# A recommender tower on eight cores: the mask as a 65th field of G, no GpSimd sums, and layer 2's first half in two blocks

### What does this kernel compute?

```python
e = stack([tbl_f[ids[:, f]] for f in range(64)], axis=1)        # (512, 64, 16)
h = x = e
for W in (W0, W1, W2):                                          # each h: (512, 128, 16)
    h = einsum('bid,bjd,ijn->bnd', x, h, W.reshape(64, Fi, 128))
    outs.append(h)
z = concatenate(outs, axis=1).sum(-1)                           # (512, 384)
h = maximum(concatenate([z, dense_ctx], 1) @ W_top1 + b_top1, 0)
h = maximum(h @ W_top2 + b_top2, 0)
y = h @ W_top3
```

### Which lines change?

- The block-diagonal matrices and G get a 65th field that holds the mask (its low part is zero), so G's last field is the sum of h1; the mask matmul and its copies go.
- No quad is a Q any more: they become V or P, one in tile 7 a D. Two D quads become V in each of tiles 2, 3, 4 and 6; in tile 7 one becomes V and one P. Tile 7 gets a DMA-added sum of its own and a second fold.
- Layer 2's fields 0 to 31 of the first 32 samples run in one block at slot 123 and fields 32 to 63 after the last quad, in place of elevens at slots 122 to 127. The G product of tile 6 moves from slot 123 to slot 124.
- Two of the 17 weight tiles of layer 0 are summed later: tile 0 contracts them as two matmuls each, and VectorE adds them at slot 6. Some steps of group 2 start up to two slots earlier, and one low part of W1 is made at slot 16 in place of 14.

The core of the diff (semaphores' declarations and renamed counts are left out):

```diff
@@ -74,12 +75,12 @@
...
     "FPDPDPDPPDPVDPVD",
-    "FDPDPVPDPDPDPDPD",
-    "FDPDPVPDPDPDPDPD",
-    "FDPDPVPDPDPDPDPD",
-    "FDPDPVPDPDPDQDQD",
-    "FDPDPDQDPDQDQDDD",
-    "FQDQDQVDQQVDDDDD",
+    "FDPDPVPDPVPDPVPD",
+    "FDPDPVPDPVPDPVPD",
+    "FDPDPVPDPVPDPVPD",
+    "FDPDPVPDPDPDVDVD",
+    "FDPDPVPDPDPDVDVD",
+    "FPDPDPVPVDVVDDDD",
 ]
...
@@ -93,12 +94,12 @@
...
 HIGH_AT = [-1, 0, 1, 3, 4, 6, 8, 9]
-LOW_AT = [1, 3, 14, 18, 20, 7, 9, 11]
+LOW_AT = [1, 3, 16, 18, 20, 7, 9, 11]
 HIGH_ORDER = sorted(range(CHUNKS), key=lambda c: HIGH_AT[c])
...
 BASE_AT = [None, 2, 11]
-W0_SUM_AT = 8
+W0_SUM_AT, W0_SUM_SLOT = 10, 6
...
@@ -111,7 +112,7 @@
...
 STEPS = NT0 + L0_LAG
-HEAD = [None, 4, -1, 5, 0]
+HEAD = [None, 4, -3, 5, 0]
 TAIL = [None, 5, 5, 5, 5]
...
@@ -121,19 +122,18 @@
...
 HALVES_SLOT = [None] + [GROUPS[g][0] * QUADS - HALVES for g in range(1, NG)]
-XT_AT = [None, 3, -1, 5, 0]
+XT_AT = [None, 3, -2, 5, 0]
 XT_SLOT = [None] + [GROUPS[g - 1][0] * QUADS + XT_AT[g] for g in range(1, NG)]
...
 H1_SLOT = [10] * (TILES - 1) + [8]
-G_SLOT = [15] * (TILES - 1) + [11]
+G_SLOT = [15] * (TILES - 1) + [12]
 BD_SLOT = [12] * (TILES - 2) + [2, 2]
...
 NARROW = SLOTS - 2
-L2_FROM = 122
-L2_STEP = 11
+L2_AT = 123
 L2_SECOND = F // 2
...
@@ -162,13 +162,11 @@
...
 ACT_INDEX = {k: e for e, k in enumerate(ACT_QUADS)}
-SECOND = [t * QUADS + ROLES[t].index("P") if "P" in ROLES[t] else None for t in range(TILES)]
+SECOND = [t * QUADS + ROLES[t].index("P") for t in range(TILES)]
 POOL_QUADS = [k for k in range(SLOTS) if ROLE[k] == "P" and k not in SECOND]
-CHAIN = {k: 1 if k // QUADS == TILES - 2 else sum(m // QUADS == k // QUADS and m < k for m in POOL_QUADS) % 2 for k in POOL_QUADS}
+CHAIN = {k: sum(m // QUADS == k // QUADS and m < k for m in POOL_QUADS) % 2 ^ (k // QUADS == TILES - 1) for k in POOL_QUADS}
 CHAIN_INDEX = {k: sum(m < k and CHAIN[m] == CHAIN[k] for m in POOL_QUADS) for k in POOL_QUADS}
-SUM_QUADS = [k for k in range(SLOTS) if ROLE[k] == "Q"]
-SUM_INDEX = {k: e for e, k in enumerate(SUM_QUADS)}
-TMP_QUADS = [k for k in range(SLOTS) if ROLE[k] in "PVQ" and k not in SECOND]
+TMP_QUADS = [k for k in range(SLOTS) if ROLE[k] in "PV" and k not in SECOND]
 TMP_INDEX = {k: e for e, k in enumerate(TMP_QUADS)}
...
@@ -233,7 +223,7 @@
...
         w2_sb = sb("w2_sb", [P, F, N])
-        gbuf = sb("gbuf", [P, F, S])
+        gbuf = sb("gbuf", [P, FG, S])
         z = sb("z", [P, ZBUFS, WIDE])
...
@@ -241,8 +231,8 @@
...
         xs_lo = sb("xs_lo", [P, TILES, F], F32R)
-        bd_hi = sb("bd_hi", [P, 2, TS // 2, F], F32R)
-        bd_lo = sb("bd_lo", [P, 2, TS // 2, F], F32R)
+        bd_hi = sb("bd_hi", [P, 2, TS // 2, FG], F32R)
+        bd_lo = sb("bd_lo", [P, 2, TS // 2, FG], F32R)
         acc_d = sb("acc_d", [P, 2, QUAD * N])
...
@@ -336,17 +323,18 @@
...
         W0_PARTS = [(1, 6), (6, 11), (11, NT0 - 1)]
+        W0_SUMS = [(0, 1, 6), (1, 6, 11), (2, 13, NT0 - 1), (2, 11, 13)]
         l0acc, xt, xt0 = l0bank[:, 0:WIDE], l0bank[:, WIDE:], yq[:, YBANKS - 1, 0:F]
...
         select_a, select_b = select[:, 0, :], select[:, 1, :]
-        g_halves = [gx[:, 0:TS // 2 * F], small[:, 512 - TS // 2 * F:]]
+        g_halves = [gx[:, 0:TS // 2 * FG], small[:, 512 - TS // 2 * FG:]]
         l2_out = [l0bank[:, 0:N], l0bank[:, N:2 * N]]
-        g_last = [yq[:, bank, 0:TS // 2 * F] for bank in G_LAST_BANK]
+        g_last = [yq[:, bank, 0:TS // 2 * FG] for bank in G_LAST_BANK]
+        h1sum = gbuf[:, F, :]
         lin1_out = [gx[:, 0:S]] + [yq[:, bank, 0:S] for bank in LIN1_BANK[1:]]
         h2_out, lin2_out, y_out_bank = l0bank[:, 2 * N:2 * N + S], small[:, 512 - P:], yq[0:1, G_LAST_BANK[1], 0:S]
-        sum_last = yq[:, G_LAST_BANK[0], 512 - TS:]
         dense_rows = [slice(m * BLOCK, m * BLOCK + D) for m in range(H1 // P)]
...
@@ -431,8 +419,8 @@
...
                 if c == 0:
-                    sp.dma_start(mask_sb[:], mask).then_inc(masks_in, 16)
-                    sp.dma_start(half_mask[:], mask2).then_inc(masks_in, 16)
+                    sp.dma_start(half_mask[0:F, :], mask[0:F, 0:TS // 2]).then_inc(masks_in, 16)
+                    sp.dma_start(half_mask[F:P, :], mask2[F:P, :]).then_inc(masks_in, 16)
...
@@ -483,10 +471,10 @@
...
                 if t >= 2:
-                    pool.wait_ge(g_ready, t - 1)
+                    pool.wait_ge(g_ready, 2 * (t - 1))
                 pool.wait_ge(xs_lo_ready, g + 1)
                 for out, in_ in ((bd_hi, xs_hi), (bd_lo, xs_lo)):
-                    nc.gpsimd.tensor_tensor(out[:, t % 2], in_[:, t:t + 1, :].bitcast(F32).to_broadcast([P, TS // 2, F]),
+                    nc.gpsimd.tensor_tensor(out[:, t % 2, :, 0:F], in_[:, t:t + 1, :].bitcast(F32).to_broadcast([P, TS // 2, F]),
                                             half_mask[:].unsqueeze(2).to_broadcast([P, TS // 2, F]), ALU.mult).then_inc(bd_ready, 1)
...
@@ -498,15 +486,6 @@
...
                                     ).then_inc(pool_add[chain], 16)
-            def pool_sum_quad(k):
-                acc = acc_p[:, k // QUADS % 2, 0, :]
-                pool.wait_ge(act_quad, ACT_INDEX[k] + 1)
-                pool.wait_ge(pool_add[0], 16 * adds_by(k // QUADS + 1, 0))
-                if SUM_INDEX[k] > 0:
-                    pool.wait_ge(pool_sum, SUM_INDEX[k])
-                nc.gpsimd.tensor_tensor(acc, acc, tmp[:, TMP_INDEX[k] % TMPS, :], ALU.add).then_inc(pool_sum, 1)
...
@@ -519,6 +498,9 @@
...
             pool.wait_ge(masks_in, 16 * 2)
+            for out, op in ((bd_hi, ALU.mult), (bd_lo, ALU.subtract)):
+                both = half_mask[:].unsqueeze(1).to_broadcast([P, 2, TS // 2])
+                nc.gpsimd.tensor_tensor(out[:, :, :, F], both, both, op).then_inc(bd_ready, 1)
             for s in range(SLOTS):
...
@@ -645,9 +623,6 @@
...
                     rows_out(1, base1_act)
-                if s == BASE_AT[2]:
-                    act.wait_ge(z_ready, DVE_Z[1])
-                    rows_out(2, base2_act)
                 if ROLE[s] != "D":
...
@@ -657,16 +632,17 @@
...
                         high(g)
+                if s == BASE_AT[2]:
+                    act.wait_ge(z_ready, DVE_Z[1])
+                    rows_out(2, base2_act)
                 if s == (TILES - 1) * QUADS + G_SLOT[TILES - 1] + 1:
                     g_out(TILES - 2)
-                    copy(h1sum[:, 0:S - TS], small[:, 0:S - TS], h1sum_part)
...
             copy(h2part[:, 0, :], l2_out[0], h2part_ready)
-            act.wait_ge(g_ready, TILES)
+            act.wait_ge(g_ready, 2 * TILES)
             g_out_last(0, L2_SECOND)
-            g_out_last(L2_SECOND, F)
-            copy(h1sum[:, S - TS:], sum_last, h2sum_ready)
+            g_out_last(L2_SECOND, FG)
             act.wait_ge(l2_ready, 2)
...
@@ -676,10 +652,10 @@
...
         def _(dve):
-            def w0_add(part):
-                a, b = W0_PARTS[part]
+            def w0_add(e):
+                part, a, b = W0_SUMS[e]
                 dve.wait_ge(w0_in[part], 32)
-                nc.vector.tensor_tensor(w0[:, a:b, :], w0[:, a:b, :], w0b_sb[:, a - 1:b - 1, :], ALU.add).then_inc(w0_sum[part], 1)
+                nc.vector.tensor_tensor(w0[:, a:b, :], w0[:, a:b, :], w0b_sb[:, a - 1:b - 1, :], ALU.add).then_inc(w0_sum[e], 1)
...
@@ -743,8 +719,8 @@
...
                     return
-                if k == NARROW - 1:
-                    dve.wait_ge(fold, 4 * t + 2)
+                if NARROW - 2 <= k < NARROW:
+                    dve.wait_ge(fold, 4 * t + 3 - (NARROW - k))
                 if k == FIRST_D[t]:
...
@@ -792,24 +766,28 @@
...
-                        dve.wait_ge(g_ready, t - 1)
+                        dve.wait_ge(g_ready, 2 * (t - 1))
                     nc.vector.tensor_tensor(h1[:, t % 2, :], acc[:, 0:N], acc[:, N:2 * N], ALU.add).then_inc(fold, 1)
...
                 acc = acc_d[:, t % 2, :]
-                if step == 0:
-                    dve.wait_ge(acc_half, 2 * accs_through(NARROW - 2))
-                    dve.wait_ge(pool_sum, len(SUM_QUADS))
-                    nc.vector.tensor_tensor(acc, acc, acc_p[:, t % 2, 0, :], ALU.add).then_inc(fold, 2)
-                elif step == 1:
+                if step < 2:
+                    chain = step
+                    dve.wait_ge(acc_half, 2 * accs_through(NARROW - 3 + step))
+                    dve.wait_ge(act_quad, ACT_INDEX[SECOND[t]] + 1)
+                    dve.wait_ge(pool_add[chain], 16 * adds_by(TILES, chain))
+                    if step == 1:
+                        dve.wait_ge(fold, 4 * t + 1)
+                    nc.vector.tensor_tensor(acc, acc, acc_p[:, t % 2, chain, :], ALU.add).then_inc(fold, 1)
+                elif step == 2:
                     dve.wait_ge(fold, 4 * t + 2)
...
                     dve.wait_ge(acc_half, 2 * accs_by(TILES))
-                    dve.wait_ge(g_ready, t - 1)
+                    dve.wait_ge(g_ready, 2 * (t - 1))
```

(88 more changed lines are left out.)

### What did one profiled run look like?

The page is one execution under the profiler, slowest core; times in us unless marked ns, Lnnn a source line. Parts: engine busy times, 40 slices in busy tenths (PEclk is TensorE's granted clock), DMA queues, the critical chain, the costliest instruction groups (busy, mean ns, idle before and its releaser), DMA issues.

```text
span 174.3 us, 3299 instructions; the slowest of 8 cores (171.3 to 174.3 us)
## 1 busy us (share of the span) xinstructions
PE 162.0 (93%) x967; PEld 121.9 (70%) x967; DVE 137.5 (79%) x442; ACT 103.3 (59%) x354; POOL 96.3 (55%) x105
## 2 busy tenths in 40 slices
PE   6938999989499899999999999999999999989994
PEld 3417843757388587787888788878878867756893
DVE  1037688793999969999988999999785999988502
ACT  2031179986823468983776698657587939950201
POOL 3781088889866347689933614353439771980000
PEclk9995799999999999999999999999999999999999
DMA  4888996266334869398588985896685458000000
GB/s 66 247 201 243 273 271 193 43 100 113 64 64 74 147 132 200 83 184 162 127 166 156 190 176 114 170 171 132 118 175 115 88 96 295 2 2 4 0 4 4
DMA packets 16086, 22.50 MB, mean 129 GB/s; under 512 B 3075, under 2 KB 9028, under 8 KB 16068
## 3 DMA queue, kind: packets, MB, share of 16 engines
q0 software_dynamic: 6208, 9.70, 33.9%
q1 hardware_dynamic: 9860, 12.58, 26.1%
HBM read 12.31 MB, written 0.00 MB: 71 GB/s over the span
## 4 chain that ended last, share of the span: by engine, by line
PE 72%; DVE 13%; issue 5%; DMA 4%; ACT 3%; POOL 2%; DVEq 0%; ACTq 0%
PE l0bank L918 16%; PE yq L959 14%; PE yq L960 13%; PE yq L961 13%; PE l0bank L966 4%; DVE acc_d L762 4%; PE yq L956 4%; DMA raw<-tables_dram,idx 3%; PE gx L997 2%; POOL raw L472 2%; DVE z L395 2%; DVE w_lo L687 1%; PE small L999 1%; DMA ids_sb<-ids_dram 1%; ACT acc_p L585 1%
## 5 line engine op out<-in xcount | busy, mean ns | idle before, releaser
L585 ACT ACTIVATE tmp<-yq,xs 128x128 f32<-128x128 f32 x224 | 63.2, 405 | 21.5 <-PE yq L961 18.1
L762 DVE SCALAR_TENSOR_TENSOR acc_d<-yq,xs,acc_d 128x128 f32<-128x128 f32 x188 | 52.2, 340 | 4.9 <-PE yq L961 3.8
L959 PE MATMUL yq<-w_hi,h_hi 128*128 128x512 f32 x117 | 55.9, 478 | 0.0
L499 POOL DMA_DIRECT2D acc_p<-tmp x36 | 32.8, 911 | 36.9 <-ACT tmp L585 29.9
L960 PE MATMUL yq<-w_lo,h_hi 128*128 128x512 f32 x117 | 46.0, 393 | 0.0
L961 PE MATMUL yq<-w_hi,h_lo 128*128 128x512 f32 x117 | 45.9, 392 | 0.0
L918 PE MATMUL l0bank<-z,w 128*128 128x256 f32 (+1 forms) x170 | 41.6, 360 | 4.6 <-DVE z L395 4.3
L472 POOL DMA_INDIRECT raw<-tables_dram,idx x32 | 36.7, 1146 | 15.7 <-PE l0bank L918 7.7
L918 PEld LDWEIGHTS l0bank<-z,w 128*128 128x128 f32 x170 | 29.6, 207 | 13.7 <-issue 5.6
L959 PEld LDWEIGHTS yq<-w_hi,h_hi 128*128 128x128 f32 x117 | 22.0, 188 | 5.4 <-issue 1.0
L961 PEld LDWEIGHTS yq<-w_hi,h_lo 128*128 128x128 f32 x117 | 22.0, 188 | 5.0
(11 more groups left out here) (119 smaller groups left out, 170.4 us busy)
## 6 DMA issues: line engine op xcount, KB each, us to landing
acc_p<-tmp POOLq DMA_DIRECT2D x36, 256.0 KB, 3.7
w_sb<-w_dram SPq DMA_DIRECT2D x8, 512.0 KB, 6.9
w_sb<-w_dram SPq DMA_DIRECT2D x16, 256.0 KB
gbuf<-w0b_dram SPq DMA_DIRECT2D x3, 320.0 KB, 8.3
w<-w0a_dram SPq DMA_DIRECT2D x2, 384.0 KB, 4.4
w<-wt_dram SPq DMA_DIRECT2D x3, 256.0 KB
raw<-tables_dram,idx POOLq DMA_INDIRECT x32, 3.9
z<-wt_dram SPq DMA_DIRECT2D x2, 256.0 KB
```

The source lines that it names most:

```text
L499: nc.gpsimd.dma_start(acc_p[:, t % 2, chain, :], tmp[:, TMP_INDEX[k] % TMPS, :], accum_op=ALU.add).then_inc(pool_add[chain], 16)
L585: ins = nc.scalar.activation(out[:, m * N:(m + 1) * N], yq[:, k % YBANKS, m * N:(m + 1) * N], ACT.Copy, scale=xs[:, t, i:i + 1])
L762: ins = nc.vector.scalar_tensor_tensor(out=acc[:, cols], in0=yq[:, k % YBANKS, cols], scalar=xs[:, t, i:i + 1], in1=acc[:, cols], op0=ALU. ...
L959: nc.tensor.matmul(bank, h0_hi[:, g % 2, lhs], w1_hi[:, rhs], start=True, stop=False)
```

### What were the times without the change?

| what | before |
|---|---|
| time, median of 3 runs | 177.03 us (175.79 to 191.6) |
| profiled execution, its own time | 176.06 us |
| its span, slowest core | 174.3 us (cores 171.3 to 174.3) |
| TensorE (PE) busy | 162.0 us, 93% |
| VectorE (DVE) busy | 137.5 us, 79% |
| ScalarE (ACT) busy | 103.3 us, 59% |
| GpSimd (POOL) busy | 96.3 us, 55% |

### Faster or slower?

New time over old: 1.0093, so slower.

The changed kernel took 177.89 us, the median of 4 runs (177.22 to 178.79), against 176.45 us for the kernel before in the same comparison. The ratio is 1.0093, with a 95% interval of 1.0052 to 1.0133: a little slower. The prediction on record was 174.0 us. Some executions of either kernel run with one die slowed, as one of the four of the kernel before did (191.6 us); they count in the medians and not in the ratios.

What follows compares the result with a forecast made beforehand. TensorE was taken to bound the kernel from 60 us on. The terms -1.9 - 1.0 - 0.5 + 0.5 + 0.3 gave -2.6 us, called -3 us with tile 0's late sum: 174.0 us, range 171.5 to 176.8.

Steps and rivals of the forecast that it cites:

- The mask matmuls: End of each G product: eight mask matmuls of 0.32 us go, six ahead of the last tile's middle, saving 1.9 us.
- The switches in the tail: Tail: four fewer rounds of quad and eleven layer-2 fields, each losing 0.38 us to switching; 1.5 us, credited as 1.0 us.
- the last mask matmuls and a freer VectorE: Last two mask matmuls gone, and the earlier VectorE without GpSimd's sums beside it: together 0.5 us saved.
- Layer 0 of tile 0: Start of the kernel: the chain of 34 passes in 6.16 us becomes 38, costing about 0.5 us more.
- ScalarE, the named way to the slow side: Tiles 6 and 7: ScalarE runs out with nine quads in each stretch, banks stay full, 179 us; no separate chance given.
- The 0.3 us of bank waits: Tiles 2, 3, 4 and 6: ScalarE gets two more quads each, which fit barely; some bank waits, 0.3 us.

### Why was the prediction wrong?

The forecast was 3 us less (174.0 us); the kernel came out 1.6 us slower, and the mechanism of the tail was wrong, not only its size. The main cause of the outcome: the change let TensorE finish early in the tail and wait 3.0 us for VectorE, and with that wait its clock fell to the lower level. The last 128 matmuls of layer 2 took 6.19 us in place of 3.63 us, and the stretch from the last G product to the end 13.8 us in place of 11.0 us. Putting 22 matmuls whose result nobody reads ahead of the wait's end, and changing nothing else, took the ratio to the kernel before from 1.0093 to 0.9921, 3.0 us.

**The mask matmuls: right, and sized too high.** Eight times 0.32 us were to go, six of them (1.9 us) ahead of the last tile's middle. From tile 0's G product to tile 5's the kernel was 1.3 us faster (75.9 to 74.6 us, the median of the cores). From the start of a G product to the next quad it took 0.79 us before and 0.56 us after: a mask matmul held TensorE for 0.24 us, six of them for 1.4 us, and the 0.32 us of its row is more than what the next matmul waited.

**The switches in the tail: the step that failed.** The forecast took 1.0 us from four rounds less of quads and layer-2 fields, and 0.5 us more from the last mask matmuls and a freer VectorE. It did see that VectorE would be the limit there, but only cut the gain from 1.5 to 1.0 us for it, as if the pace of single quads were the limit. VectorE's work on tile 7 should have been added up to its end. After the change TensorE's last quad is done at about 153.4 us, and VectorE has h1 at 160.76 us: from 152.12 us on a multiply-add quad, an add, a fold, a quad, a half fold and two quads, each waiting for the one before. TensorE has 1.96 us of layer 2 and the tower's small products to do in that time. So where no DMA add was late, tile 5's G product to the last one took 11.8 + 9.1 = 20.9 us, against 21.1 us before: of the 1.5 us nothing but 0.2 us came. Before the change the fields in elevens spaced the quads 1.68 us apart, and VectorE had h1 ready to be added 1.4 us after the last of them (161.12 and 162.54 us).

The freer VectorE was real. In the kernel before, VectorE's subtraction for the low part of h1, beside one of GpSimd's sums, holds up tile 6's G product on every core:

```profile
152.26 1.36 DVE L726 TENSOR_TENSOR h_lo<-h,h_hi 128x128 fp32r<-128x128 f32 x1
...
153.68 0.38 PE L997 MATMUL gx<-bd_hi,h_lo 64*128 64x256 f32 x1 [0.64 <-DVE h_lo L726]
```

After, the same subtraction takes 0.28 us, the product stands one slot later, and that wait is gone. In the changed kernel this bought nothing, since TensorE waits at the next product, tile 7's, instead.

**The clock: missing from the sum.** Nothing in the forecast asked what TensorE's idle time does to its clock; it put this at nothing. The trace of the kernel after shows it: idle for 1.4 and 3.0 us between 156 and 161 us, and a granted clock of 0.53 from 158 to 166 us. With layer 2's two blocks alone in the old kernel, the kernel was 2.2% slower, with a wait of only 1.6 us and the same fall on six of eight cores, so the blocks by themselves bring it about. With the elevens put back into the new kernel the ratio was 0.9995 (1.006 if four longer times are counted in), and the last 128 matmuls still took 5.0 to 6.0 us: undoing the blocks alone is not enough, and what is left, probably tile 7's new roles, makes VectorE late too. The Trainium skill, "TensorE: Matmul & The Clock Gate", section "HAM oscillation — how this bites in real kernels", says that a wait between bursts of matmuls can throttle the array again, so that the next burst starts cold. By that rule the burst behind this tail's wait should start slow, and the trace agrees, with 0.53 from 158 to 166 us.

**The DMA adds: not seen.** Tile 7 got three adds by DMA in place of GpSimd's sums, and its first one on a chain waits for tile 6's last, which took 6.72 us to land. On five of eight cores that made VectorE 1.5 us later. With semaphores of their own for tile 7's adds, and the clock still falling, the ratio was 0.9999.

**Layer 0 of tile 0: the cost as forecast, and won back.** Two weight tiles contracted as two matmuls each were to cost 0.5 us (four passes at the old 6.16/34 us each would be 0.7). On the slowest cores the 38 passes took 7.1 us (13.18 to 20.25) in place of 6.2 us for 34, but under different clocks. Four cores of each trace had the lower clock for the same 3.4 us of the chain; there it took, from the first start to the last, 5.4 to 5.75 us before and 5.9 to 6.3 us after, 0.6 us more by the medians. Tile 0's G product still came at 63.6 us (median of cores) and at 63.7 us before, so what the split cost was won back before that point. Which of the moved steps did so wasn't tried.

**ScalarE, the named way to the slow side: it did not happen.** It was to run out in tiles 6 and 7 and give 179 us. It was busy 9.66 of 10 us between 140 and 150 us, and TensorE still had a matmul under way all the time there; from G product to G product each of tiles 1 to 5 took 0.2 to 0.4 us less than before. The 0.3 us of bank waits that the forecast added didn't come either. The time did end on the slow side, by another way.

The sum by the trace, with the median of the cores for each stage: -0.1 to tile 0's product, -1.3 from there to tile 5's, +4.2 from there to the end (2.8 of it behind the last G product), +2.7 us in all. The stages' medians are of different cores; the median core's whole span grew by 2.1 us (171.7 to 173.9), the slowest core's by 1.1 us, and the time by 0.9% of 176.45, 1.6 us. The range of 171.5 to 176.8 us missed by 1.1 us. That the time stayed within 2%, to which the forecast gave its highest chance, is luck: no term of its sum pointed to the slow side.

### What carries over to other kernels?

Work that looks like filler between the steps of a bounded engine may be what paces it. Before bunching it, add up the slower engine's whole dependent chain from the last input it gets; if the faster engine has less work than that left, the switches saved come back as idle time. And idle time ahead of a matmul burst can cost twice: count the burst behind it at the lower clock. Matmuls that nobody reads, put into the gap, kept the clock up here (1.0093 to 0.9921); put behind the wait they cost more than they gave (1.0145). Moving real work into the gap wasn't tried. A semaphore that counts a chain of DMA adds makes each wait for the one before; where two adds go to different accumulators, give them semaphores of their own (1.0093 to 0.9999 here).

### What did the hardware show that was not expected?

How little idle time goes with a fall of the granted clock. On the slowest core of the changed kernel it was 4.4 us in two pieces, and the last 128 matmuls took 6.26 us by the timeline. On the three cores that had the wait of 2.8 to 3.0 us alone they took 5.0 to 5.7 us. With the elevens put back, three cores had one wait of 1.2 us, and the same matmuls took 5.1 to 5.4 us. With the blocks alone in the old kernel, one wait of 1.6 us, and another of 1.6 us some 10 us ahead of it, brought the fall on six of eight cores, and not on two. In the kernel before, where the same wait is 0.2 us, they took 3.70 us on every core. Matmuls whose result nobody reads, 2.16 us of them in the gap, kept the clock up on all eight.

VectorE's fold of 128x512 took 1.26 us at 147.85 us in the kernel before, beside GpSimd's tensor operations, and 0.69 us in the same kernel at 157.33 us, with none beside it; a subtraction of 128x128 took 1.36 us beside one of GpSimd's sums and 0.28 us in the changed kernel. Both slow ones lie on the old kernel's chain of waits, the second with a wait of TensorE behind it.
